# Routed experts, narrow self-attention, diagonal attention and two feed-forward blocks of a twelve-stage kernel reordered

**Profiler page.** One profiled execution on the slowest core, in us unless ns is written; L12 is line 12 of the kernel. 1 busy time (PEld: TensorE's weight loads), 2 busy tenths in 40 slices (PEclk: granted clock), 3 DMA queues, 4 the chain that ended last, 5 costly groups with the idle time before them and its releaser, 6 DMA issues. The chain is left out here.

```text
span 7233.3 us, 187535 instructions
## 1 busy us (share of the span) xinstructions
PE 6303.2 (87%) x75053; PEld 3922.4 (54%) x75053; DVE 4347.9 (60%) x10220; ACT 3847.3 (53%) x9411; POOL 1414.8 (20%) x986
## 2 busy tenths in 40 slices
PE   7978999997999979999998899667878986999878
PEld 4554555555445546666666344334555653666652
DVE  5757888885446557777775333443445754666631
ACT  4755777774126636666665333564435752666631
POOL 1212111110002234343441000221021211222200
PEclk9998999997999979999999899668989997999996
DMA  0006666662000046565652000002430002787700
GB/s 24 2 12 179 166 172 172 167 164 57 0 4 9 1 130 163 155 169 149 170 150 66 30 0 0 7 1 100 172 83 26 1 3 90 238 244 242 238 15 9
DMA packets 288115, 683.56 MB, mean 95 GB/s; under 512 B 114682, under 2 KB 145912, under 8 KB 286544
## 3 DMA queue, kind: packets, MB, share of 16 engines
q1 hardware_dynamic: 284240, 663.88, 31.6%
q0 software_dynamic: 3072, 8.46, 0.5%
HBM read 413.78 MB, written 242.88 MB: 91 GB/s over the span
## 5 line engine op out<-in xcount | busy, mean ns | idle before, releaser
L996 DVE CUSTOM_DVE_ANT_0 s4x_junk<-s4x_ps_ring,s4x_maskb 100x482 f32<-100x482 f32 (+1 forms) x1536 | 929.4, 656 | 277.4 <-PE s4x_ps_ring L718 244.3
L999 DVE TENSOR_REDUCE s1x_seg_max<-s1x_ps_ring 100x1 f32<-100x482 f32 (+1 forms) x1536 | 909.6, 653 | 176.7 <-PE s1x_ps_ring L718 174.8
L882 ACT ACTIVATE s4x_p<-s4x_ps_sc 128x800 f32<-128x800 f32 x768 | 601.4, 836 | 122.1 <-PE s4x_ps_sc L771 121.0
L882 ACT ACTIVATE s1x_p<-s1x_ps_sc 128x800 f32<-128x800 f32 x768 | 599.0, 836 | 66.1 <-PE s1x_ps_sc L771 65.6
L999 DVE TENSOR_REDUCE s10x_seg_max<-s10x_ps_ring 100x1 f32<-100x482 f32 (+1 forms) x768 | 460.9, 653 | 248.0 <-PE s10x_ps_ring L718 232.5
L718 PE MATMUL s1x_ps_ring<-s1x_kst,s1x_qmax 48*100 48x482 bf16 (+1 forms) x1536 | 414.9, 402 | 47.5 <-DVE s1x_seg_max L999 19.7
L379 DVE TENSOR_TENSOR s5f_hid<-s5f_acted,s5f_ps_wt 128x400 f32<-128x400 f32 x288 | 164.0, 571 | 328.9 <-ACT s5f_acted L356 227.3
L718 PE MATMUL s4x_ps_ring<-s4x_kst,s4x_qmax 48*100 48x482 bf16 (+1 forms) x1536 | 342.0, 394 | 18.9 <-DMA s4x_kst<-k_parts 15.1
L789 PE MATMUL s4x_ps_zps<-s4x_p,s4x_v 128*32 128x100 f32 x12288 | 345.4, 252 | 3.6 <-issue 3.6
L789 PE MATMUL s1x_ps_zps<-s1x_p,s1x_v 128*32 128x100 f32 x12288 | 347.3, 254 | 0.0
L356 ACT ACTIVATE s5f_acted<-s5f_ps_gate,s5f_b 128x400 f32<-128x400 f32 x288 | 170.8, 594 | 313.0 <-PE s5f_ps_gate L317 312.5
(11 more groups left out here) (678 smaller groups left out, 14267.4 us busy)
## 6 DMA issues: line engine op xcount, KB each, us to landing
k_parts<-s1x_k SPq DMA_DIRECT2D x192, 384.0 KB, 6.6
s1x_kst<-k_parts SPq DMA_DIRECT2D x256, 288.0 KB, 4.8
k_parts<-s4x_k SPq DMA_DIRECT2D x192, 384.0 KB, 6.7
s4x_kst<-k_parts SPq DMA_DIRECT2D x256, 288.0 KB, 4.7
k_parts<-s10x_k SPq DMA_DIRECT2D x192, 384.0 KB, 5.1
s10x_kst<-k_parts SPq DMA_DIRECT2D x128, 576.0 KB, 6.1
s7xa_ctx<-in_ctx SPq DMA_DIRECT2D x32, 768.0 KB, 4.4
s1x_ctx<-in_ctxT SPq DMA_DIRECT2D x32, 722.0 KB, 7.1
```

Source lines behind the costliest of these rows:

```text
L882: nc.scalar.activation(p[g % NP][:, :, :], sc[g % 2][:, :, 0:4 * S], ACT.Exp, scale=scale).then_inc(exp_done, 1)
L996: nc.vector.tensor_tensor_reduce(junk[((3 * pair + sg) * X + x) % 2][:, 0:w], bank[0:S, 0:w], maskb[bj][:, at:at + w], 1.0, -3.0e38, ALU.a ...
L999: nc.vector.tensor_reduce(top, bank[0:S, 0:w], AX.X, ALU.max).then_inc(ring_dve, 1)
```

**Starting point.**

| what | value |
|---|---|
| median of three runs (lowest to highest) | 7224.13 us (7221.8 to 7235.65) |
| profiled execution, own time | 7235.25 us |
| profiled execution, span | 7233.3 us |
| mean granted TensorE clock | 0.923 |
| PE busy | 6303.2 us (87%) |
| DVE busy | 4347.9 us (60%) |
| ACT busy | 3847.3 us (53%) |
| POOL busy | 1414.8 us (20%) |

**Task.**

```python
# feed-forward of layers 0 and 1: 8 experts, top 2 of a softmax router (layer 1: router bias, renormalised, and one shared expert for all tokens)
weights = softmax(x @ router)            # the six smallest of eight set to 0
y = sum_e weights[:, e] * ((silu(x @ w1_gate[e]) * (x @ w1_up[e])) @ w2[e])     # layer 0, 256 hidden
y = sum_e weights[:, e] * (gelu(x @ w1[e] + b1[e]) @ w2[e] + b2[e])             # layer 1, 512 hidden

# self-attention of layer 2: 16 heads of 8 features
scores = jnp.einsum('bhqd,bhkd->bhqk', q, k) * scale
scores = scores + alibi_bias(H, L)[None]
attn = jax.nn.softmax(scores, axis=-1)
ctx = jnp.einsum('bhqk,bhkd->bhqd', attn, v)

# layer 3, in the cross-attention sublayer: one-head self-attention with only the diagonal kept off -inf, later a ReLU feed-forward
scores = jnp.where(diag[None, :, :], scores, -jnp.inf)
ff = jax.nn.relu(x @ lin1_w.T + lin1_b) @ lin2_w.T + lin2_b

# feed-forward of layer 3: ternary weights and a low-rank term
h = _bitlinear(x, w_fc) + gate * (x @ v.T @ fast_b.T @ u.T)
r = jnp.maximum(h, 0.0)
return _bitlinear(r * r, w_proj)
```

**Patch.** In s2 and s5 router and experts become one stage: one expert (the shared one in s5) is worked through for all groups first, next to the router, and GpSimd adds it in; the experts' weights go through DRAM and come back spread over the partitions by DMA, so the weight matmul goes; a third hidden buffer lets the second matmul lag by two. In s6 the turned probabilities get PSUM banks and a second SBUF buffer of their own, the four score matmuls of a batch are issued behind one wait, the steps are ordered as a pipeline by quarter batches, and half of the copies of the turned probabilities move from ACT to DVE; all projections share one bank. In s10s five steps of successive groups overlap, and the scaling of the probabilities moves to GpSimd. In s10f and s11 loops are unrolled, with a third hidden buffer. In s11 the low-rank product is folded into the weights once, the square moves from DVE to GpSimd, both ternary weights are made in the same stage, and their loads are issued during the layer norm.

```diff
-def top2_weights(nc, name, G, xn, router, router_b, n_shared, normalise, combT):
...
+def routed_experts(nc, name, G, xT, xn, router, router_b, n_shared, normalise, w1, w2, n_exp, n_hidden, gated, b1, b2):
...
+    HC = n_hidden // 128
+    FIRST = n_exp - 1 if n_shared else 0
+    REST = [e for e in range(n_exp) if e != FIRST]
+    UNITS = [(a, FIRST, c) for a in range(NG) for c in range(HC)] + [(NG + a, e, c) for a in range(NG) for e in REST for c in range(HC)]
+    N1, N2 = NG * HC, len(REST) * HC
...
+    EVACUATIONS = {HC * (a + 1) + 1: a for a in range(NG)}
+    TURNS = {6 * HC - 1: 0, 7 * HC - 1: 1, **{N1 + a * N2 + 3: a + 2 for a in range(NG - 2)}}
...
+        wt = [st.sb(f"wt{j}", [128, E, GT]) for j in range(2)]
...
+        hid = [st.sb(f"hid{j}", [128, GT]) for j in range(3)]
+        gate_ps = [st.ps(f"gate{j}", [128, BANK]) for j in range(2)]
+        up_ps = [st.ps(f"up{j}", [128, BANK]) for j in range(2)]
+        out_ps = [st.ps(f"out{j}", [128, BANK]) for j in range(2)]
...
+            for dst, s in first:
+                sp.dma_start(dst, s).then_inc(loaded_first, 16)
+            for dst, s in rest:
+                sp.dma_start(dst, s).then_inc(loaded_rest, 16)
...
+                sp.dma_start(G["comb_dram"][a, :, :], combT[0:E, columns(a)]).then_inc(written, 16)
+                sp.wait_ge(written, 16 * (a + 1))
...
+                for part, landed in ((slice(0, LOW), low_in), (slice(LOW, E), high_in)):
+                    sp.dma_start(wt[a % 2][:, part, :], G["comb_dram"][a, part, :].partition_broadcast(128)).then_inc(landed[a % 2], 16)
...
+            def project(v):
+                a, e, c = UNITS[v]
+                j = v % 2
+                x = xn[:, columns(a)]
+                if v == 0:
+                    pe.wait_ge(loaded_first, 16 * len(first))
+                if v == N1:
+                    pe.wait_ge(loaded_rest, 16 * len(rest))
...
+                m = nc.tensor.matmul(gate_ps[j][:, 0:GT], w1_sb[:, e, parts[c]], x, start=True, stop=True)
...
+                nc.tensor.matmul(out_ps[a % 2][:, 0:GT], w2_sb[:, e, c, :], hid[v % 3][:, :], start=start, stop=stop).then_inc(hid_used, 1)
...
+            for v in range(len(UNITS)):
+                project(v)
+                if v >= 2:
+                    reduce(v - 2)
+                if v in TURNS:
+                    turn(TURNS[v])
...
+                nc.scalar.activation(y[:, columns(a)], out_ps[a % 2][:, 0:GT], ACT.Copy).then_inc(evacuated, 1)
...
+                    nc.gpsimd.tensor_tensor(hid[v % 3][:, :], acted[j][:, :], up[j][:, :], ALU.mult).then_inc(hid_first, 1)
...
+                    nc.gpsimd.tensor_tensor(part, part, wt[a % 2][:, FIRST, :], ALU.mult).then_inc(weighted, 1)
+                    pool.wait_ge(weighted, a + 1)
+                nc.gpsimd.tensor_tensor(xT[:, columns(a)], xT[:, columns(a)], part, ALU.add).then_inc(pool_added, 1)
...
-            for b in range(B):
-                a = nc.vector.tensor_tensor(pair[:, b, :, :], other(b), own(b), ALU.is_gt)
-                c = nc.vector.tensor_tensor(tie[:, b, :, :], other(b), own(b), ALU.is_equal)
...
+            other = prob[:, :, :].unsqueeze(2).to_broadcast([S, B, E, E])
+            own = prob[:, :, :].unsqueeze(3).to_broadcast([S, B, E, E])
+            nc.vector.tensor_tensor(pair[:, :, :, :], other, own, ALU.is_gt)
+            link(nc.vector.tensor_tensor(tie[:, :, :, :], other, own, ALU.is_equal))
...
-                        nc.tensor.matmul(wt_ps[e % 2][:, 0:GT], pick[:, e, :], combT[:, bass.ds(g * GT, GT)],
-                                         start=True, stop=True).then_inc(wt_ready, 1)
...
-                    nc.vector.tensor_tensor(hid[j][:, :], src[:, :], wt_ps[e % 2][:, 0:GT], ALU.mult).then_inc(hid_ready, 1)
...
+                nc.vector.tensor_tensor(hid[v % 3][:, :], src[:, :], wt[a % 2][:, e, :], ALU.mult).then_inc(hid_ready, 1)
...
@@ -1393,10 +1438,21 @@
 def narrow_self_attention(nc, name, G, acc, src, wq, wk, wv, wo, table):
...
+        prT = [st.sb(f"prT{j}", [S, H, S]) for j in range(2)]
...
+        tps = [st.ps(f"t{j}", [128, BANK]) for j in range(2)]
...
+            def scores(u):
...
+                if g == 0:
+                    after(pe, t_ready, u)
...
-            for b in range(B):
-                for g in range(4):
-                    turn(b, g)
-                for u in next_units(b):
-                    project(u)
-                if b + 1 < B:
+            for s in range(-4, STEPS + 3):
+                if s % 4 == 0 and s + 4 < STEPS:
                     for g in range(4):
-                        scores(b + 1, g)
-                if b % GB == 1 and b > GB:
-                    project_out(b // GB - 1)
-                values(b)
-            project_out(NG - 1)
+                        scores(s + 4 + g)
+                if 0 < s <= STEPS:
+                    turn(s - 1)
+                if s % 4 == 0 and s // 4 in BEHIND:
+                    fill(BEHIND[s // 4])
+                if s % 4 == 2 and s >= 6:
+                    values((s - 6) // 4)
+            fill(NUMBER["o", NG - 1])
         @block.gpsimd
         def _(pool):
-            for b in range(B):
-                for g in range(4):
-                    pool.wait_ge(inv_ready, 4 * b + g + 1)
...
+            for s in range(STEPS + 4):
+                if s < STEPS:
+                    softmax(s)
+                if s % 2 and 2 <= s < STEPS + 2:
+                    copy_turned(s - 2)
+                if s % 4 == 3 and s >= 7:
+                    copy_z((s - 7) // 4)
...
+            for s in range(-3, STEPS + 2):
+                if s + 3 < STEPS:
+                    lowest(s + 3)
+                if s % 2 == 0 and s >= 2:
+                    copy_turned(s - 2)
+                if 0 <= s < STEPS:
+                    invert(s)
+                if s % 4 == 2 and s // 4 in BEHIND:
+                    read(BEHIND[s // 4])
...
-                    nc.tensor.matmul(lr_ps[:, 0:GT], vT, x, start=True, stop=True).then_inc(lr_full, 1)
-                    pe.wait_ge(lr_read, 2 * g + 1)
-                    nc.tensor.matmul(lr_ps[:, 0:GT], fbT, t1[:, :], start=True, stop=True).then_inc(lr_full, 1)
-                    pe.wait_ge(lr_read, 2 * g + 2)
...
-                            m = nc.tensor.matmul(h_ps[c % 2][:, 0:GT], uT[:, c * 128:(c + 1) * 128], t2[:, :], start=False, stop=True)
...
+            for u in range(len(UNITS)):
+                project(u)
+                if u >= 2:
+                    reduce(u - 2)
...
+            for i in range(NG + 4):
+                if i < NG:
+                    project(i)
+                if 1 <= i < NG + 1:
+                    scores(i - 1)
+                if 2 <= i < NG + 2:
+                    turn(i - 2)
+                if 3 <= i < NG + 3:
+                    values(i - 3)
+                if i >= 4:
+                    project_out(i - 4)
...
+            for i in range(NG + 3):
+                if i < NG:
+                    copy_q(i)
+                if 1 <= i < NG + 1:
+                    softmax(i - 1)
+                if 2 <= i < NG + 2:
+                    copy_turned(i - 2)
+                if i >= 3:
+                    copy_z(i - 3)
...
+            nc.tensor.matmul(lr_ps[:, :], fast_b, uT, start=True, stop=True).then_inc(lr_full, 1)
+            pe.wait_ge(lr_read, 1)
+            nc.tensor.matmul(lr_ps[:, :], v, bu[:, :], start=True, stop=True).then_inc(lr_full, 1)
+            turn(0)
...
+            for u in range(2, len(UNITS)):
+                project(u)
+                reduce(u - 1)
...
+                nc.gpsimd.tensor_tensor(hid[u % 3][:, :], rel[u % 2][:, :], rel[u % 2][:, :], ALU.mult).then_inc(hid_ready, 1)
...
+            nc.vector.tensor_tensor(fcT[:, :, :], turn_ps[0][:, :].rearrange("p (c n) -> p c n", c=HC), vbu[:, :, :], ALU.add).then_inc(fcT_ready, 1)
+            ternary(1, proj, 1)
...
+        layer_norm(nc, "s11ln", G, G["xT"], G["xn"], loads=(weights_in, [
...
```

More of the change, by code:

```diff
@@ L80, in after, with layer_norm @@
         eng.wait_ge(sem, n)
-def layer_norm(nc, name, G, src, dst, gain=None, shift=None):
+def layer_norm(nc, name, G, src, dst, gain=None, shift=None, loads=None):
     HALF, BANDS = GT // 2, 2 * NG
@@ L105, in columns, with _ @@
             return slice(g * GT, (g + 1) * GT)
+        @block.sync
+        def _(sp):
+            if loads:
+                landed, pairs = loads
+                for into, s in pairs:
+                    sp.dma_start(into, s).then_inc(landed, 16)
         @block.tensor
@@ new lines, in routed_experts @@
+        low_in = [st.sem(f"low_in{j}") for j in range(2)]
+        high_in = [st.sem(f"high_in{j}") for j in range(2)]
+        loads = [(w_sb[:, :], router), (earlier[:, :, :], G["earlier_dram"])]
+        if router_b is not None:
+            loads.append((rb[:, :], router_b.partition_broadcast(S)))
+        first = [(w1_sb[:, FIRST, :], w1[:, FIRST, :]), (w2_sb[:, FIRST, :, :], w2[:, FIRST, :, :])]
```

(176 more changed lines are left out.)

711 lines of the change are left out of this document (324 added, 387 removed).

**Predicted.** TensorE was to pace the expert stages, ACT or DVE the narrow self-attention. Gains of 237, 105, 48, 98 and 4 us sum to 492 us off 7224 us, or 6732 us; predicted 6735 us, range 6665 to 6820 us.

**After the run.** The kernel now needs 7.8% less time.

The changed kernel takes 6668.47 us (median of four runs, 6654.32 to 6672.32) against 7225.54 us before (7221.8 to 7235.65): a ratio of 0.9223, 95% interval 0.9207 to 0.924, a gain of 557 us where 489 us had been forecast. The median lies just inside the forecast's range of 6665 to 6820 us; by the ratio, the 7224.13 us from which the forecast started become 6663 us, just under it.

A forecast was written before the change was run, and what follows sets the result against it.

The forecast's parts named there:

- The expert stages: Two expert stages, paced by TensorE: weight matmuls out, router hidden; 280 and 412 us expected, gain 102 + 135 = 237 us.
- The feared way out: Weights' DRAM round trips hold up every expert group and the narrow pipeline stalls: ending at 7300 us; slower 0.02.
- The narrow self-attention: 400 us for 32 batches; once pipelined, ACT or DVE binds at 8.8 us a batch, 282 us plus ramp: gain 105 us.
- handshakes: Narrow self-attention: included in the 8.8 us taken per batch, where ACT had 8.0 us before giving away two copies.
- the ramp of 13 us: Narrow self-attention: 13 us of ramp added to the 282 us of pipelined batches.
- The diagonal attention: Diagonal attention stage: overlapping its groups takes it from 118 to about 70 us, gain 48 us.
- The last feed-forward: Last stretch, 188 us: 75 us if the clock rises, 110 if it stays at 1.2 GHz; took 90, gain 98 us.
- Its two terms: Last stretch: units bound by the ACT and GpSimd chain at about 1.5 us, 48 us, and 20 us for the weights.

**Why the prediction was right in direction and 68 us short in its gain.**

**The main cause.** The kernel got faster by 557 us because its waiting and surplus work lay in five stages, and the change took most of it out: 234 us came from the two routed-expert stages, where TensorE now works 98 to 99% of the time, 150 us from the narrow self-attention, which now runs at ACT's pace, 115 us from the last feed-forward and 65 us from the diagonal attention, of the 581 us between the two traces. The new self-attention alone, put into the kernel before, gave 151 us of the 557. Between the two traces the rebuilt stages gained 570 us where 492 us had been forecast; 45 of these 78 us are the self-attention's.

**The expert stages: the step held.** The forecast took 0.67 us for every weight matmul that went, hid the router, and came to 237 us; the traces show 234 us. With one matmul put back before every routed expert of every group, 120 in all, the kernel took 79 us more, 0.66 us each, so the 136 that were removed stand for some 90 us. With TensorE made to wait for the router it took 26 us more, where TensorE stood still for 15 us in s2 and 17 us in s5: in s2 some of it came back, because the overlap with DVE slows GpSimd's part of the first expert. The rest is read from the traces alone: the time from the stage's first layer norm matmul to the first expert matmul fell from 78 to 37 us and from 85 to 39 us, 88 us together, which includes the router's 26 us and the loads. And a matmul took 0.69 us from first to last where it had taken 0.74 to 0.75 us, some 56 us over both stages. What changed there are the waits for the hidden block: the weight loads of the second matmuls waited 56 us (s2) and 119 us (s5) for it before, and 6 and 1 us after. The deeper hidden buffer wasn't undone by itself. The feared way out, weights through DRAM that hold up every expert group, did not come: TensorE was busy without a gap from 1800 to 2000 us in s2 and from 3920 to 4220 us in s5.

**The narrow self-attention: the step that failed.** The forecast named the right engine, ACT. It had its work as 8.0 us a batch less two copies, which is about 7.1 us, but added handshakes to it, without a row that priced them, and took 8.8 us a batch; measured were 7.2 us. The pipeline has no handshake left on its path: ACT was busy 97.5 of 100 us in the middle of the stage. Over 32 batches this step was 51 us too dear; the ramp of 13 us came out at about 20 us, and the gain was put 45 us too small. The new order of the steps, with what came with it, did more than the PSUM banks. In the kernel before, a bank of its own for the turned probabilities with the old order gave 7 us in the stage; in the changed kernel, one bank in place of two cost 26 us of 150, and with one bank in both the new stage was still 117 us shorter than the old. The copies of a batch stood in a row in ACT's program behind its last exponentials and a trip over DVE, GpSimd and TensorE; now each stands two quarter batches behind its own exponentials, with others between. Of the rest of the rebuilding, all copies back on ACT cost 16 us in the stage, and scores in pairs somewhere from nothing to 12 us. The order was never undone by itself, so its share of the 117 us is argued from the timelines and not shown; the second SBUF buffer for the turned probabilities is the rival left, though in the old order with one bank all 98 us of ACT's idle time before these copies were for the turned bank and none for that buffer.

**The diagonal attention: right mechanism, small size.** The forecast overlapped the groups and took 70 us, without working, for what had been 118 us; it was 54 us. It says nothing of the clock: TensorE's own 72 us of busy time, which alone would have filled the 70, became 43 us as the granted clock rose from 0.69 to 0.97. TensorE's longest wait, 29 us for DVE's scaling of the probabilities, fell to 4 us for GpSimd's. This is read from the two traces; no run changed this stage alone.

**The last feed-forward: the right branch at a hedged size.** The forecast named 75 us if the clock rises and 110 us if it stays, and took 90 us; it was 72 us. Its two terms, 32 units of 1.5 us and 20 us for the weights, add up to 68 us, not 75. The unit was right: once the clock was up, one followed the other every 1.57 us, the weight loads of its second matmul waiting for GpSimd. The clock had been held low by the 16-row matmuls: with the same matmuls padded to 128 rows in the kernel before, the stretch fell from 169 to 109 us and the kernel by 58 us. So about 58 of the 115 us are clock. Of the remaining 57 us, 14 are the shorter way from the layer norm to the first matmul of the feed-forward's groups (46 to 32 us, merged loads and ternary weights) and 43 are the 48 matmuls fewer and shorter waits; these were not run apart.

**The clock.** The Trainium skill, page "TensorE: Matmul & The Clock Gate", section "HAM oscillation — how this bites in real kernels", ties a clock that falls in mid-kernel to idle gaps of TensorE, as between slices that wait for DMA. The stage that waited most fits that: the narrow self-attention stood at 0.61 and rose to 0.81 as its waits went. The last feed-forward does not: there the clock was at 0.50 in a 10 us stretch in which TensorE was busy for all 10 us, and zero rows, with waits no shorter, brought the stretch of 169 us from 0.64 to 0.95. Here the measurement decides, and a busy share alone did not foretell the clock.

**What to carry to other kernels.**

Once a stage is pipelined so that its fullest engine never waits, price it by that engine's work alone; handshakes that show in a serial trace are not a surcharge on the pipelined one. Another buffer may help little while an engine's program puts a waiting copy ahead of ready work (7 of 434 us here): check the order first. Where the granted clock is low in a busy stretch, look for matmuls with few rows, and fold them into the weights or pad them; padding with zeros is also the quickest test of whether they are the cause.

**What the runs showed of the hardware.**

With 40 16-row float32 matmuls among 112 the clock alternated between its two levels though TensorE was 88% busy; the same stream with 128 rows, 112 of them zeros, ran at 0.95 and took 109 us in place of 169 us. Eight 9-row matmuls among 584 in the changed s5 did no such thing: the clock was 1.00 from 3920 to 4220 us. Four 32-row score matmuls in a row (eight records) took 0.93 us together at the full clock, and two in a row 0.92 us, where back-to-back matmuls of 400 columns and 128 rows start 0.67 us apart. GpSimd and DVE slowed each other when both worked on float32 blocks in SBUF: with GpSimd's 128 x 400 products beside it, a DVE operation of 100 x 2048 elements took 3.0 to 3.1 us in place of 2.29 us, and the products 2.2 us each in place of 1.03 us. With the router run first, where neither worked beside the other, the same DVE operations took 2.28 to 2.29 us and the products 1.03 us. TensorE and ACT are not the cause on DVE's side: in s5 of the changed kernel the same comparison took 2.29 us while both worked and GpSimd did not.
